# Three PSUM banks for B and C, one normalisation for eight heads, gates in four blocks

**Profile.** How to read it: one execution, slowest core, us unless ns; L and a number is a source line. 1 busy time by engine, 2 the same in 40 slices (tenths; PEclk the granted TensorE clock), 3 DMA queues, 4 the chain that set the end, 5 groups by cost and what they waited for, 6 DMA issues and landing times.

```text
span 5017.7 us, 61655 instructions
## 1 busy us (share of the span) xinstructions
PE 3728.3 (74%) x17013; PEld 2297.0 (46%) x17013; DVE 3247.5 (65%) x11285; ACT 2152.8 (43%) x6166; POOL 3233.8 (64%) x3222
## 2 busy tenths in 40 slices
PE   5686778876689667885789668976788688766656
PEld 3333344343455444563456345544456355544522
DVE  4477666558775778569766777577856852364155
ACT  1354444343345434453445334543445354544321
POOL 1377664456677767676777767776767777777700
PEclk9898879887798878897889779987889798977766
DMA  1011111121122212221222112221122122211200
GB/s 24 21 50 51 45 46 39 39 58 49 46 58 69 60 45 54 65 66 43 53 58 71 54 46 57 71 60 45 54 65 66 48 61 71 62 51 51 61 1 1
DMA packets 240286, 255.19 MB, mean 51 GB/s; under 512 B 183521, under 2 KB 184193, under 8 KB 239938
## 3 DMA queue, kind: packets, MB, share of 16 engines
q0 software_dynamic: 102400, 209.92, 15.1%
q1 hardware_dynamic: 129090, 31.86, 2.8%
q10 hardware_dynamic: 8448, 9.44, 0.6%
HBM read 249.93 MB, written 1.05 MB: 50 GB/s over the span
## 4 chain that ended last, share of the span: by engine, by line
PE 39%; DVE 33%; POOL 11%; issue 7%; DVEq 5%; ACT 4%; DMA 0%; POOLq 0%; ACTq 0%
POOL rows L613 11%; PE bank L727 8%; PE bank L798 5%; PE bank L813 4%; DVE mwork L1768 4%; PE bank L677 3%; PE bank L689 3%; DVE weight L1657 3%; DVE mwork L1774 2%; DVE look L1605 2%; DVE xzg L1723 2%; PE bank L872 2%; ACT rows L1100 2%; PE bank L947 2%; DVEq L1766 1%
## 5 line engine op out<-in xcount | busy, mean ns | idle before, releaser
L613 POOL DMA_INDIRECT rows<-in_kv_table,ids_now x3200 | 3213.5, 1004 | 1464.5 <-issue 995.3
L1100 ACT ACTIVATE rows<-rows,w_ring 128x128 f32<-128x128 f32 x3200 | 1002.1, 393 | 93.6 <-DMA rows<-in_kv_table,ids_now 91.3
L727 PE MATMUL bank<-rows,idf 128*128 128x128 f32 x5632 | 756.5, 298 | 99.6 <-DVE rows L1471 87.4
L727 PEld LDWEIGHTS bank<-rows,idf 128*128 128x128 f32 x5632 | 745.3, 214 | 175.9 <-DVE rows L1471 107.3
L1657 DVE SCALAR_TENSOR_TENSOR weight<-bank,weight 128x512 f32<-128x512 f32 x448 | 309.7, 691 | 630.2 <-PE bank L820 619.9
L798 PE MATMUL bank<-weight,tab 128*128 128x512 f32 x896 | 513.8, 658 | 7.6 <-DVE weight L1657 7.6
L1151 ACT ACTIVATE weight<-bank 128x512 f32<-128x512 f32 x448 | 265.1, 592 | 523.4 <-PE bank L798 512.8
L813 PE MATMUL bank<-part,pick 128*128 128x512 bf16 x1344 | 411.6, 420 | 71.8 <-DVE weight L1657 69.9
L1107 ACT ACTIVATE k_now<-bank 128x64 f32<-128x64 f32 x200 | 44.5, 222 | 856.3 <-PE bank L727 856.3
L942 PE MATMUL bank<-bc,spread 128*128 128x512 bf16 x256 | 114.0, 445 | 374.0 <-DVE mwork L1774 369.3
L1244 ACT ACTIVATE mwork<-dt,negA 128x512 f32<-128x512 f32 x256 | 183.3, 717 | 370.8 <-DVE mwork L1768 210.3
(11 more groups left out here) (303 smaller groups left out, 6106.6 us busy)
## 6 DMA issues: line engine op xcount, KB each, us to landing
rows<-in_kv_table,ids_now POOLq DMA_INDIRECT x3200
tab<-in_kv_table SPq DMA_DIRECT2D x448, 64.0 KB
mwork<-in_W_gT ACTq DMA_DIRECT2D x8, 1024.0 KB, 5.6
out<-h ACTq DMA_DIRECT2D x8, 128.0 KB, 2.0
xzg<-in_ids_by_feature SPq DMA_DIRECT2D x1, 512.0 KB, 3.6
eW<-in_L_ffn_W SPq DMA_DIRECT2D x2, 256.0 KB
wqpk<-in_L_ffn_Wq_pk SPq DMA_DIRECT2D x2, 128.0 KB
wq<-in_L_ffn_Wq SPq DMA_DIRECT2D x2, 128.0 KB
```

Source lines behind the costliest of these rows:

```text
L613: pool.indirect_dma_start(rows[:, slot, k, :], None, A["kv_table"], bass.IndirectOffsetOnAxis(ap=ids_now[:, parity, c:c + 1], axis=0),).th ...
L727: last = mm(bank[0][:, 0:2 * D], idf[:], rows[:, slot_of(b, j, hd), k, :], start=(k == 0), stop=(k == n - 1))
L1100: last = ac(rows[:, slot, k, :], rows[:, slot, k, :], ACT.Copy, scale=w_ring[:, t % RING, c:c + 1])
```

**Old kernel.**

| | before |
|---|---|
| median of 3 runs, us | 5019.51 |
| profiled execution, us | 5019.51 |
| its span, us | 5017.7 |
| mean granted TensorE clock, share of full | 0.847 |
| TensorE busy, us (share of the span) | 3728.3 (74%) |
| VectorE busy | 3247.5 (65%) |
| ScalarE busy | 2152.8 (43%) |
| GpSimd busy | 3233.8 (64%) |
| chain that ended last | TensorE 39%, VectorE 33%, GpSimd 11%, issue 7% |

**Task.**

```python
# attention: keys and values are gathered from a table (16 rows for each token and head), then
sim = jnp.einsum('bihd,bjhd->bhij', q, k)              # 8 heads of 64, causal
attn = jax.nn.softmax(jnp.where(causal, sim, neg), axis=-1)
out = jnp.einsum('bhij,bjhd->bhid', attn, v)
h = h + out.transpose(0, 2, 1, 3).reshape(b, n, HEADS * DIM) @ Wo
...
# state-space layer on the normalised h, 128 channels each way, 16 states
xz = hidden_states @ W_in.T
xz = xz + (jnp.mean(xz, axis=1, keepdims=True) @ W_g.T + b_g)
x_f, z_f, x_b, z_b = jnp.split(xz, 4, axis=-1)
...
xa = silu(x)
xdbl = xa @ W_xp.T
dt = jax.nn.softplus(dt_low @ W_dt.T + b_dt)
def step(h, xs):
    dA = jnp.exp(dt_t[..., None] * A)
    h = h * dA + (dt_t * u_t)[..., None] * B_t[:, None, :]
    y = jnp.einsum('bdn,bn->bd', h, C_t)
...
return (ys + u * D) * silu(z)
```

**Patch.**

- State n's B and C go to banks 4 to 6 in turn, B(n) to bank 4 + 2n mod 3 and C(n) to 4 + (2n+1) mod 3, where B had banks 4 and 6 and C bank 5. TensorE's step n issues B(n), the sum of y for state n-2 and C(n); it was C(n), B(n+1) and the sum for n-1. B(n) waits for hC of state n-2, C(n) for dBu of state n-1.
- The eight heads' outputs get 64 columns each of bank 7, and one reciprocal and one multiplication of 128x512 normalise them after the last head. The scores run two heads ahead instead of one.
- The gates are opened (1 + exp, reciprocal, multiplication) block by block: x of both directions ahead of the first direction, the two z between the states of the first direction. The softplus is spread over more steps, and the pace weights are adapted.

```diff
-GATES_STEPS, OUT_STEPS, EXPERTS_STEPS = 8, 2, 12
+GATES_STEPS, OUT_STEPS, EXPERTS_STEPS = 10, 2, 12
-DIRECTION_STEPS = NST + 6
+SOFTPLUS_STEPS = 7
+DIRECTION_STEPS = SOFTPLUS_STEPS + NST + 2
...
-            weights = [turn(3), (GATES_STEPS, 34), (DIRECTION_STEPS, 29), turn(0), (DIRECTION_STEPS, 29),
+            halves = [(SOFTPLUS_STEPS, 20), (NST + 2, 29)]
+            weights = [turn(3), (GATES_STEPS, 28), *halves, turn(0), *halves,
                        (OUT_STEPS, 20), turn(1), (EXPERTS_STEPS, 30), turn(2)]
...
-                  (last, [0] * (TPB - 1) * GATHER + [0, 0, 0, 3, 2, 0]))
+                  (last, [0] * (TPB - 1) * GATHER + [0, 0, 0, 2, 2, 0]))
...
 TensorE, attend
                 def mix_values(u):
                     pe.wait_ge(a_Tsb, g + u + 1)
-                    pe.wait_ge(a_norm, g + u)
                     for j in range(i + 1):
-                        last = mm(bank[7][:, 0:D], probT[:, u % 2, j, :], val[:, par, j, u, :],
+                        last = mm(bank[7][:, D * u:D * u + D], probT[:, u % 2, j, :], val[:, par, j, u, :],
                                   start=(j == 0), stop=(j == i))
...
                 scores(0)
+                scores(1)
                 yield
                 for u in range(HEADS):
-                    if u + 1 < HEADS:
-                        scores(u + 1)
+                    if u + 2 < HEADS:
+                        scores(u + 2)
                     turn_probs(u)
...
-                pe.wait_ge(a_norm, g + HEADS)
+                pe.wait_ge(a_norm, t + 1)
...
 TensorE, direction
                 def spread_B(n):
                     if n >= 2:
-                        pe.wait_ge(dBu_in, n0 + n - 1)
-                    mm(bank[4 + 2 * (n % 2)][:, :], spread3[:, n:n + 1].broadcast_to([P, P]), bc3[:],
+                        pe.wait_ge(hC_in, n0 + n - 1)
+                    mm(bank[4 + 2 * n % 3][:, :], spread3[:, n:n + 1].broadcast_to([P, P]), bc3[:],
                        start=True, stop=True).then_inc(B_ps, 1)
 
                 def spread_C(n):
                     if n >= 1:
-                        pe.wait_ge(hC_in, n0 + n)
-                    mm(bank[5][:, :], spread3[:, NST + n:NST + n + 1].broadcast_to([P, P]), bc3[:],
+                        pe.wait_ge(dBu_in, n0 + n)
+                    mm(bank[4 + (2 * n + 1) % 3][:, :], spread3[:, NST + n:NST + n + 1].broadcast_to([P, P]), bc3[:],
                        start=True, stop=True).then_inc(C_ps, 1)
...
-                pe.wait_ge(act_in, b + 1)
+                pe.wait_ge(act_in, 2 * b + d + 1)
...
-                yield
-                yield
+                yield from idle(SOFTPLUS_STEPS - 1)
                 pe.wait_ge(bc_in, m + 1)
-                spread_B(0)
-                pe.wait_ge(sp_e, m + 1)
-                yield
                 for n in range(NST):
+                    spread_B(n)
+                    if n == 2:
+                        pe.wait_ge(sp_e, m + 1)
+                    if n >= 2:
+                        add_y(n - 2)
                     spread_C(n)
-                    if n + 1 < NST:
-                        spread_B(n + 1)
-                    if n > 0:
-                        add_y(n - 1)
                     yield
+                add_y(NST - 2)
                 add_y(NST - 1)
...
 ScalarE, gates
-                for c in range(4):
-                    last = ac(gate[:, c, :], xz[:, c, :], ACT.Exp, bias=ngsh[:, c:c + 1], scale=-1.0)
-                last.then_inc(sig_e, 1)
-                yield from idle(3)
+                for c in (0, 2, 1, 3):
+                    ac(gate[:, c, :], xz[:, c, :], ACT.Exp, bias=ngsh[:, c:c + 1], scale=-1.0).then_inc(sig_e, 1)
+                yield from idle(GATES_STEPS - 5)
...
 VectorE, attend
-                def normalise(u):
-                    dve.wait_ge(a_o, g + u + 1)
-                    dve.reciprocal(rrow[:], psum_row[:, u % 4:u % 4 + 1])
+                def normalise():
+                    dve.wait_ge(a_o, g + HEADS)
+                    by_head = [P, HEADS, D]
+                    seq(lambda: dve.reciprocal(rrow[:], psum_row[:]),
+                        lambda: tt(o_now[:].rearrange("p (a d) -> p a d", d=D),
+                                   bank[7][:, :].rearrange("p (a d) -> p a d", d=D),
+                                   bc(rrow[:], by_head, 2), ALU.mult).then_inc(a_norm, 1))
                     dve.drain()
-                    ts(o_now[:, D * u:D * u + D], bank[7][:, 0:D], rrow[:, 0:1], None, ALU.mult).then_inc(a_norm, 1)
-                    dve.drain()
...
                 for u in range(HEADS):
-                    if u >= 2:
-                        normalise(u - 2)
                     if u + 1 < HEADS:
                         row_max(u + 1)
                     yield
-                normalise(HEADS - 2)
-                normalise(HEADS - 1)
+                normalise()
...
 VectorE, gates
-                dve.wait_ge(sig_e, b + 1)
-                g2 = gate[:, :, :].rearrange("p c s -> p (c s)")
-                seq(lambda: ts(g2, g2, 1.0, None, ALU.add),
-                    lambda: dve.reciprocal(g2, g2))
-                dve.drain()
-                yield
-                for c in (0, 2, 1, 3):
-
-                    last = stt(out=xz[:, c, :], in0=xz[:, c, :], scalar=gsh[:, c:c + 1], in1=gate[:, c, :],
-                               op0=ALU.add, op1=ALU.mult)
-                last.then_inc(act_in, 1)
-                dve.drain()
-                yield
+                yield
+                open_gate(b, 0)
+                yield
+                through_gate(0).then_inc(act_in, 1)
+                open_gate(b, 2)
+                yield
+                through_gate(2).then_inc(act_in, 1)
+                dve.drain()
+                yield
+
+            def open_gate(b, c):
+                dve.wait_ge(sig_e, 4 * b + (1, 3, 2, 4)[c])
+                seq(lambda: ts(gate[:, c, :], gate[:, c, :], 1.0, None, ALU.add),
+                    lambda: dve.reciprocal(gate[:, c, :], gate[:, c, :]))
+                dve.drain()
+
+            def through_gate(c):
+                return stt(out=xz[:, c, :], in0=xz[:, c, :], scalar=gsh[:, c:c + 1], in1=gate[:, c, :],
+                           op0=ALU.add, op1=ALU.mult)
...
 VectorE, direction (the softplus's operations, unchanged, also get two more yields between them and one behind)
-                    tt(dBu, dtu[:], bank[4 + 2 * (n % 2)][:, :], ALU.mult).then_inc(dBu_in, 1)
+                    tt(dBu, dtu[:], bank[4 + 2 * n % 3][:, :], ALU.mult).then_inc(dBu_in, 1)
...
-                    tt(hC[:, n % 2, :], hst, bank[5][:, :], ALU.mult).then_inc(hC_in, 1)
+                    tt(hC[:, n % 2, :], hst, bank[4 + (2 * n + 1) % 3][:, :], ALU.mult).then_inc(hC_in, 1)
+                    if d == 0 and n in (4, 8):
+                        open_gate(b, n // 4 * 2 - 1)
+                    if d == 0 and n in (5, 9):
+                        through_gate(n // 4 * 2 - 1)
+                        dve.drain()
                     yield
```

More of the change, by code:

```diff
@@ L186, in program @@
         negmax = sb("negmax", [P, 2])
-        psum_row = sb("psum_row", [P, 4])
+        psum_row = sb("psum_row", [P, HEADS])
         qz = sb("qz", [P, HEADS, P])
-        rrow = sb("rrow", [P, 1])
+        rrow = sb("rrow", [P, HEADS])
         xzg = sb("xzg", [P, 8, S])
@@ L1195, in expo @@
                     ac(prob[:, u % 2, 0:w], bank[4 + u % 2][:, 0:w], ACT.Exp, bias=negmax[:, u % 2:u % 2 + 1],
-                       accum_out=psum_row[:, u % 4:u % 4 + 1]).then_inc(a_exp, 1)
+                       accum_out=psum_row[:, u:u + 1]).then_inc(a_exp, 1)
                 act.wait_ge(aq_ps, t + 1)
@@ L1255, in direction @@
                 ac(sp_u, sp_w, ACT.Exp, scale=-1.0).then_inc(sp_e, 1)
-                yield from idle(2)
+                yield from idle(SOFTPLUS_STEPS - 2)
                 act.wait_ge(dt_in, m + 1)
@@ L1748, in direction @@
                 seq(lambda: ts(sp_w, sp_u, 2.0, None, ALU.add),
-                    lambda: dve.reciprocal(sp_w, sp_w),
-                    lambda: tt(sp_u, sp_u, sp_w, ALU.mult),
+                    lambda: dve.reciprocal(sp_w, sp_w))
+                dve.drain()
+                yield
+                seq(lambda: tt(sp_u, sp_u, sp_w, ALU.mult),
                     lambda: tt(sp_w, sp_u, sp_u, ALU.mult),
@@ L1755, in direction @@
                 seq(*(lambda c=c: stt(out=sp_l, in0=sp_l, scalar=c, in1=sp_w, op0=ALU.add, op1=ALU.mult)
-                      for c in ATANH[-2:0:-1]),
-                    lambda: stt(out=sp_l, in0=sp_l, scalar=ATANH[0], in1=sp_u, op0=ALU.add, op1=ALU.mult),
+                      for c in ATANH[-2:0:-1]))
+                dve.drain()
+                yield
+                seq(lambda: stt(out=sp_l, in0=sp_l, scalar=ATANH[0], in1=sp_u, op0=ALU.add, op1=ALU.mult),
                     lambda: tt(dt[:], sp_l, sp_relu, ALU.add).then_inc(dt_in, 1),
```

**Forecast.** It took GpSimd's gathers, delayed by work sharing the in-order queues, as the bound. Gains of 80 us in the middle, 10 in the first batch and 10 in the tail sum to 100 us: 4,920 us, 4,835 to 4,995 in 8 of 10.

**Outcome.** New time over old: 0.9765, so faster.

| | before | after |
|---|---|---|
| median, us | 5020.93 (4 runs, 5014.78 to 5039.3) | 4906.95 (4 runs, 4897.02 to 4911.9) |
| span of the profiled execution, us | 5017.7 | 4910.1 |
| end of the last gather, us (last start + its length) | 4764.8 | 4661.2 |
| from there to the end, us | 252.9 | 248.9 |

The ratio of the runs is 0.9765, with a 95% interval of 0.9734 to 0.9795: 2.35% faster, 114 us by the medians. Of the 107.6 us by which the profiled spans differ, 103.6 us lie ahead of the end of the last gather and 4.0 us behind it.

A forecast was written before the change was run, and what follows sets the result against it.

The forecast's parts named there:

- The limit: GpSimd's gathers end late: 3,200 at 1.31 us with issue, 4,209 of 5,018 us; its other idle time can be won.
- The sum by place: Gain of 100 us: 80 us in the middle, 10 in the first batch, 10 in the tail after the last gather.
- two gains named for the end: In the tail of some 250 us, the gate opens about 7 us sooner and the last heads run less in step.
- The waits as a stock of time: Waits at C's spread, head mix and reciprocal shrink or go; most overlap others, so 40% of the middle's 200 us counted.
- TensorE's 369.3 us wait for hC: Before the spread of C; with three banks it waits only for the previous state's dBu, about 2 us earlier in VectorE's step.
- 149.7 and 137.1 us of waits at the normalisation: TensorE's wait before the head's mix and VectorE's before the reciprocal; both go with the one normalisation.
- 85 us of VectorE work: Head normalisation: 72.7 and 40.8 us in 256 pairs become 32 pairs of about 0.9 us, 85 us less.
- 12.95 us reciprocal: The gate's reciprocal, at whose end the first direction starts, is cut in four; no separate gain in the middle was given.
- The way to the other side: Slower if B, issued in its own step, delays VectorE 0.45 us in 256 states: 115 us back, about 5,035 us; chance 0.07.
- 40% of the lost time in the middle: Five batches from 1,130 to 3,720 us lose about 200 us of gather time; 40% is counted as won, 80 us.

**Why the prediction was right in its time, and which of its steps missed.**

The forecast was 4,920 us (4,835 to 4,995), 100 us less; 4,906.95 us were measured, 114 us less.

**The main cause of the gain: the heads' normalisation.** With only this part put into the kernel before (the eight outputs side by side in one bank, one reciprocal and one multiplication after the last head, the scores two heads ahead) it took 4946.1 us, 0.9838 of before: about 81 of the 118 us that the whole change's 0.9765 means. With only the three banks for B and C and TensorE's new order it took 5002.04 us, 0.9951, about 25 us; and with just these put back in the whole change 4941.84 us, 0.9832, so that they are worth 0.67% there, 34 us.

**The limit: right.** The prediction said that the gathers end late, that each costs 1.31 us with its issue, and that what can be won is the time in which they wait for the work beside them: a gather needs a free slot, and a slot is free when TensorE has summed its unit. The gathers' wait for TensorE's sums fell from 354.9 to 243.3 us, and with the small changes of the gathers' own length and issue this gives the 103.6 us by which the last gather ended sooner, to 0.1 us.

**The sum by place: close, in part by luck.** 80 us were counted in the middle, 10 in the first batch and 10 after the last gather. The first batch's gathers ended 8.6 us sooner, the others took 95.0 us less, and 4.0 us were won behind the last one. In the first batch no waiting was won, though: its gathers waited 104.7 us for the sums before and 105.6 us after. Of the two gains named for the end, the gate that opens sooner is there: with only the gates changed the stretch after the last gather took 248.8 us instead of 252.9. The last heads' normalisation brought nothing there: with it alone the stretch took 254.9 us.

**The waits as a stock of time: this is where the prediction was weak.** It named TensorE's 369.3 us wait for hC (state times C, which VectorE forms) first, then 149.7 and 137.1 us of waits at the normalisation and 85 us of VectorE work, and discounted them all together; it did not say which part would bring the gain. The longest wait brought little. With the normalisation alone TensorE's wait for hC grew, to 383.8 us, and the kernel was 81 us faster. With the banks alone TensorE's waits in the directions fell from 381 to 268 us, but 84.6 of these 113 us came back as waits for VectorE at the products of the dense heads, and the kernel gained 25 us. In the whole change these waits shrank by about 100 us, 0.4 us for each of 256 states, not by all of it: 173.6 us are now a wait for dBu (the input times B), which VectorE also reaches late.

**The terms of the normalisation.** With the outputs side by side but the 8 pairs of reciprocal and multiplication kept, in a row after the last head, the kernel took 0.9915 of before (43 us); with one pair for eight heads 0.9814 (another 51 us). The second step took work from VectorE, which the prediction named but gave no term of its own. It also took 107 us of waiting from TensorE, which with the 8 pairs in a row waited 115.5 us for them at the ends of the tiles and with the one pair 8.9 us. How much of the 51 us is due to which stays open. A multiplication of 64 columns takes 284 ns and one of 512 columns 692 ns, so eight times the columns cost 2.4 times as much; and at 0.60 us a pair, with the drains between, the 8 pairs hold VectorE's queue for 4.7 us, where one pair holds it 1.0. The 85 us of busy time were thus 120 us of queue. The Trainium skill, "VectorE: DVE Perf Modes", section on the TRN2 errata, says that VectorE's instructions with a source in SBUF pay a fixed extra latency each, so that many small tiles pay it over and over, and gives (N+151)/0.96 ns for an fp32 addition of two tensors; for N = 512 that is 691 ns. This trace's multiplication of two tensors, one of them in PSUM, agrees with 692. For N = 64 an estimate by the same formula is 224 ns; the 64-column one here is another form, with a scalar for each partition, and the measured 284 ns decides.

**The gates: the step that failed.** The prediction counted the 12.95 us reciprocal, at whose end the first direction starts, among the causes of the loss in the middle. With only the gates opened in blocks, the softplus in more steps and the new pace, TensorE's wait for the gates fell from 131.2 to 17.5 us, and the kernel took 5048.96 us, 1.0045 of before: slower, with 23.7 us more of waiting for the gathers. Beside the new normalisation this part makes no difference (0.9832 with, 0.9838 without). Why it costs 0.45% by itself and nothing beside the heads stays open; cutting the reciprocal, spreading the softplus and the new pace were not tried apart.

**The way to the other side: not taken.** B, issued in its own step, could have left VectorE waiting at the start of each state, at 0.45 us each. VectorE's idle time before dBu rose from 5.0 to 21.6 us in all, 0.06 us a state.

**Why the sum came out all the same.** 40% of the lost time in the middle was taken as recoverable from all parts together. No row stood behind that share; it came near, since the gathers after the first batch waited 250.2 us before and 137.6 us after, 45% less. The time was right by this share, and not by knowing the parts.

**What to carry to other kernels.**

In a kernel where several engines with fixed orders wait for each other, the length of an engine's wait doesn't tell what its removal is worth: here 114 us of TensorE's waiting at one line were taken away for a loss of 0.45% (the gates alone), and 81 us were won while TensorE's longest wait grew (the normalisation alone). A wait that is removed at one line can come back at another, so look at the engine's whole idle time too: with those 114 us gone it fell by 31 us. Follow the wait of the engine that ends last (here the gathers' wait for the sums), and ask which engine is late for it; on that engine, small instructions are worth a look, since eight pairs over 64 columns with their drains held the queue for about five times as long as one pair over 512.

Where a change has several parts, take each alone and take it out of the whole: the sum of the three alone (banks, normalisation, gates) was 1.66% and the whole 2.35%.

**What was not expected of the hardware.**

The indirect transfers, 3,200 of the same in every kernel here, took between 1,001 and 1,012 ns on average from one profile to the next, 3202.5 to 3237.3 us in all. That spread of 35 us is as large as the smaller effects of this study. The four kernels that were profiled on one chip lie at 3,224.2 to 3,237.3 us, the two on another at 3,202.5 and 3,209.3. With the banks alone the gathers waited 43.4 us less and were themselves 23.8 us longer than in the profile of before, so that the last one ended only about 18 us sooner; whether longer transfers are due to the change, to the run or to the chip was not settled. Waits and lengths of the limiting engine are best read apart for this reason.
